# Three graph hops by 26 block products a hop on 4x4 blocks of A, in place of 7 products a hop on 2x2 blocks

### What does this kernel compute?

```python
h = jnp.maximum(_layernorm(x, axis=-1), 0.0)
def _chebyshev(adj, x, order):
    def step(carry, _):
        nxt = jnp.einsum('ij,bjc->bic', adj, carry)
        return (nxt, nxt)
    _, xs = lax.scan(step, x, None, length=order)
    return jnp.moveaxis(xs, 0, -1)
parts = [x_1[..., None], _chebyshev(adj0, x_1, 3), _chebyshev(adj1, x_1, 3)]   # x_1 = h, adj0 = adj1 = adj
y_1 = jnp.einsum('bnik,iok->bno', jnp.concatenate(parts, axis=3), weight_1)
return x + y_1
```

### What was edited?

A hop becomes 26 products on 4x4 blocks of A (512 x 512) and 4x2 of U. A product is now 2 steps of the same size, so there are 156 steps in all. Each entry of `PRODUCTS` lists signed blocks of A, of U, and of the result. When the next product's results agree, the product stays in PSUM and the next adds to it (`carried`, `targets`). Sums of U are changed in place from one product to the next (`right_sums`). Left sums of up to six blocks are made by GpSimd, and beyond three loads also by VectorE (`add_left_late`). In the first hop the raw left panel, and from the second product on the raw right side, is copied to PSUM by ScalarE, and VectorE reads it there for the lo part. There are 5 raw slots, where 6 were, and the ring holds 8 right sides, where it held 12. All terms Y of a unit now go to fixed places.

```diff
-QB = NB // 2
+QB = NB // 4
 PRODUCTS = [
-    (((1, 1),), 0, ((1, 0), (0, 0)), -1, {(0, 0): 1, (1, 0): 1}),
...
+    ((43,), (31, 41), (31, 41)),
+    ((43, -34), (32, 41), (42, -31)),
+    ((23, 34, -31, -33), (32,), (-31, -32)),
+    ((13, 32, 43, -33), (31, -32), (-31,)),
+    ((23,), (21, 31), (21, 22, 31, 32)),
+    ((32, -23), (21, 31, -32), (22, 31, 32)),
+    ((32,), (22, 32, -21, -31), (22, 32)),
+    ((21, 41, -14), (12, 22), (11, 12, 21, 22)),
+    ((11, 13, -21, -41), (11,), (11, 12)),
+    ((12, -21, -41), (12, 22, -11), (11, 12, 21)),
+    ((12,), (11, 21, -12, -22), (11, 21)),
+    ((14,), (12, 22, 41), (11, 21, 42)),
+    ((22, 42, -12, -23), (21,), (21,)),
+    ((13,), (31, -11), (11, 31)),
+    ((14, -24, -41), (22, 42), (41, 42, -21, -22)),
+    ((24, 44, -14, -43), (41,), (41, 42)),
+    ((24, 42, -14), (22, 42, -41), (41, 42, -21)),
+    ((42,), (21, 41, -22, -42), (41, -21)),
+    ((41,), (11, 22, 42), (12, 41, -21)),
+    ((11, 41, -12, -31), (12, -11), (12,)),
+    ((34,), (32, 42), (32, 42)),
+    ((14, 44, -34, -42), (42, -41), (42,)),
+    ((13, 31), (11, -32), (31, -12)),
+    ((31,), (32, -12), (-12, -32)),
+    ((14, -41), (12, 22, 42), (12, 22, -42)),
+    ((14, 22, -21, -24, -32, -41), (22,), (22,)),
 ]
-RAW = 6
+RAW = 5
-RING = 12
+RING = 8
+def carried(r):
+    if r + 1 == NP:
+        return False
+    here, after = signs(PRODUCTS[r][2]), signs(PRODUCTS[r + 1][2])
+    apart = minus(here, after)
+    return len(apart) < len(here) and all(abs(f) == 1 for f in apart.values())
+def targets(r):
+    here = signs(PRODUCTS[r][2])
+    return minus(here, signs(PRODUCTS[r + 1][2])) if carried(r) else here
+def late_adds(t):
+    return min(max(loads(t) - 3, 0), 2)
+def early_adds(t):
+    return loads(t) - 1 - late_adds(t)
+        def left_by_psum(t):
+            return 0 < t < NP * SP
+        def right_by_psum(k):
+            return k >= QB
@@ gpsimd
-            def sum_left(t):
...
+            def add_left(t):
+                into = a_raw[:, raw_slot(t, 0), :]
+                for i in range(1, early_adds(t) + 1):
...
+                    wait_raw(pool, t, i)
+                    nc.gpsimd.tensor_tensor(into, into, a_raw[:, raw_slot(t, i), :],
+                                            ALU.add if lefts(t)[i] > 0 else ALU.subtract).then_inc(a_added, 1)
+            def add_right(k):
...
+                into = r_sum[:, r_sum_slot(k), :]
+                for i, (one, two, sign) in enumerate(R_SUMS[r]):
...
+                            pool.wait_ge(r_hi_ready, older + 1)
...
+                    first, second = (home(hop, b, row) if b else into for b in (one, two))
+                    nc.gpsimd.tensor_tensor(into, first, second, ALU.add if sign > 0 else ALU.subtract
+                                            ).then_inc(r_added, 1)
@@ tensor, step
+                        more = r > 0 and carried(r - 1)
+                        nc.tensor.matmul(bank, hi, u_lo, start=j == 0 and not more, stop=False, skip_group_check=more)
+                        nc.tensor.matmul(bank, hi, u_hi, start=False, stop=False, skip_group_check=more)
+                        last = nc.tensor.matmul(bank, lo, u_hi, start=False, stop=j == QB - 1, skip_group_check=more)
@@ scalar, left_hi and right_hi
+                if left_by_psum(t):
...
+                    nc.scalar.activation(ps_left, raw, ACT.Copy)
...
+                if right_by_psum(k):
...
+                    nc.scalar.activation(ps_right[k % 2][:], right_side(k), ACT.Copy)
@@ vector
+            def add_left_late(t):
+                into = a_raw[:, raw_slot(t, 0), :]
+                for i in range(early_adds(t) + 1, loads(t)):
...
+                    wait_raw(dve, t, i)
+                    nc.vector.tensor_tensor(into, into, a_raw[:, raw_slot(t, i), :],
+                                            ALU.add if lefts(t)[i] > 0 else ALU.subtract).then_inc(a_added_late, 1)
             def gather(e):
...
-                for q in into:
+                for b in into:
...
             for t in range(STEPS):
-                if t >= 2:
-                    gather(t - 2)
+                if t:
+                    gather(2 * t - 1)
                 if t + 1 < STEPS:
                     left_lo(t + 1)
+                gather(2 * t)
                 for k in prepared_at(t):
                     right_lo(k)
+                if t + 2 < STEPS:
+                    add_left_late(t + 2)
```

More of the change, by code:

```diff
@@ L34 @@
 TOTAL = HOPS * NP
[L35 to L41, removed]
+SP = 2
+STEPS = TOTAL * SP
+BLOCKS = [31, 41, 42, 32, 21, 22, 12, 11]
 LK = 4 * 2 * P
-RAW = 6
+RAW = 5
 XIN = 4
@@ L48 @@
 WARM = 40
-RING = 12
[L52 to L68, removed]
-def loads(t):
-    return len(terms(t)[0]) if t < NP * QB else 1
+RING = 8
+EARLY = {18 + 2 * k: k for k in range(QB)}
@@ new lines, in signs, with minus @@
+def signs(blocks):
+    return {abs(b): 1 if b > 0 else -1 for b in blocks}
+def minus(one, other):
+    out = {b: one.get(b, 0) - other.get(b, 0) for b in {**one, **other}}
+    return {b: out[b] for b in sorted(out) if out[b]}
+def carried(r):
[7 more added lines that the diff above has]
+    return minus(here, signs(PRODUCTS[r + 1][2])) if carried(r) else here
@@ new lines, in right_sums @@
+def right_sums():
+    plans, sums = [], None
+    for r, (_, blocks, _) in enumerate(PRODUCTS):
+        if len(blocks) == 1:
+            plans.append([])
+            continue
+        want = signs(blocks)
+        best = [(blocks[0], abs(blocks[1]), want[abs(blocks[1])])]
+        best += [(0, abs(b), want[abs(b)]) for b in blocks[2:]]
+        if sums is not None and r > 1:
+            plus = minus(want, sums)
+            if len(plus) < len(best) and all(abs(f) == 1 for f in plus.values()):
+                best = [(0, b, f) for b, f in plus.items()]
+            turned = minus(want, {b: -f for b, f in sums.items()})
+            first = [b for b, f in turned.items() if f > 0]
+            if first and len(turned) < len(best) and all(abs(f) == 1 for f in turned.values()):
+                best = [(first[0], 0, -1)] + [(0, b, f) for b, f in turned.items() if b != first[0]]
+        plans.append(best)
+        sums = want
+    return plans
@@ new lines, with lefts @@
+R_SUMS = right_sums()
+FIRST = {b: min(r for r in range(NP) if b in targets(r)) for b in BLOCKS}
+FINAL = {b: max(r for r in range(NP) if b in targets(r)) for b in BLOCKS}
+LAST_READ = {b: max(r for r in range(NP)
+                    if PRODUCTS[r][1] == (b,) or any(b in (one, two) for one, two, _ in R_SUMS[r])) for b in BLOCKS}
+def lefts(t):
+    return PRODUCTS[t // SP % NP][0]
+def loads(t):
+    return len(lefts(t)) if t < NP * SP else 1
+def late_adds(t):
+    return min(max(loads(t) - 3, 0), 2)
@@ L76, in raw_before, with early_before, late_before @@
+def early_adds(t):
+    return loads(t) - 1 - late_adds(t)
 def raw_before(t):
     return sum(loads(i) for i in range(t))
+def early_before(t):
+    return sum(early_adds(i) for i in range(t))
+def late_before(t):
+    return sum(late_adds(i) for i in range(t))
 def raw_slots():
     slots, held, last = [], [], {}
+    free = [1, 2, 3, 4, 0]
     for t in range(STEPS):
         for i in range(loads(t)):
-            k = len(slots)
-            first = raw_before(NP * QB)
-            slot = (k + 4) % RAW if k < first else (k - first) % (RAW - 1)
+            among = range(RAW if t < NP * SP else RAW - 1)
+            slot = min((v for v in among if last.get(v) != (t, 0)), key=lambda v: free[v])
@@ L90, in raw_slots @@
             held.append(last.get(slot))
             slots.append(slot)
-            last[slot] = (t, i, k)
+            last[slot] = (t, i)
+            free[slot] = 10 + t - 2 + 0.25 * i if i else 10 + t + (1 if loads(t) > 1 else 0)
     return slots, held
@@ L97 @@
 RAW_COUNT = [RAW_SLOT[:k + 1].count(RAW_SLOT[k]) for k in range(len(RAW_SLOT))]
-def l_sums_before(t):
-    return sum(loads(i) == 2 for i in range(t))
+SUMMED = [r for r, p in enumerate(PRODUCTS) if len(p[0]) > 1]
 def kept_before(t, slot):
[L106 to L118, removed]
@@ L121, in r_sum_older @@
[L121 to L125, removed]
-def prepared_at(t):
[L130 to L155, removed]
+    return sum(loads(i) > 1 and RAW_SLOT[raw_before(i)] == slot for i in range(t))
@@ new lines, in r_adds_before, with y_plan @@
+def r_adds_before(k):
+    n, j = divmod(k, QB)
+    each = [len(R_SUMS[i % NP]) for i in range(n + 1)]
+    return QB * sum(each[:n]) + j * each[n]
+def prepared_at(t):
+    n, h = divmod(t, SP)
+    return [QB * (n + 1) + 2 * h + i for i in range(2) if n + 1 < TOTAL]
+def y_plan():
+    plan = {}
+    for hop in range(1, HOPS):
+        for b in sorted(BLOCKS, key=lambda b: FIRST[b]):
+            t = SP * (NP * (hop - 1) + LAST_READ[b] + 1)
+            while t in plan:
+                t += 1
+            plan[t] = (hop, b)
+    return plan
@@ new lines, with x_plan @@
+Y_PLAN = y_plan()
+def x_plan():
```

(284 more changed lines are left out.)

166 lines of the change are left out of this document (45 added, 121 removed), and 6 rows, old and new, of the table PRODUCTS.

### What does the profiler show before the change?

The page is one execution under the profiler, slowest core; times in us unless marked ns, Lnnn a source line. Parts: engine busy times, 40 slices in busy tenths (PEclk is TensorE's granted clock), DMA queues, the critical chain, the costliest instruction groups (busy, mean ns, idle before and its releaser), DMA issues.

```text
span 1036.3 us, 12599 instructions
## 1 busy us (share of the span) xinstructions
PE 1026.9 (99%) x4584; PEld 847.6 (82%) x4584; DVE 653.6 (63%) x1002; ACT 363.3 (35%) x603; POOL 368.7 (36%) x231
## 2 busy tenths in 40 slices
PE   9999999999999999999999999999999999999998
PEld 7877888878888888888888888888888888888887
DVE  6888567998778667556555455664665555555542
ACT  6999623323232332223322332233222322323221
POOL 3354116797466357201312013445611223312110
PEclk9999999999999999999999999999999999999999
DMA  5768736878997558722234222647523436434331
GB/s 181 248 229 302 264 135 232 296 284 286 345 308 258 212 174 315 273 94 90 101 102 180 86 100 79 241 168 295 192 102 119 146 102 221 135 122 153 142 112 71
DMA packets 62188, 194.21 MB, mean 187 GB/s; under 512 B 6448, under 2 KB 6448, under 8 KB 59824
## 3 DMA queue, kind: packets, MB, share of 16 engines
q1 hardware_dynamic: 51760, 164.06, 45.5%
q10 hardware_dynamic: 10368, 29.36, 7.4%
HBM read 145.16 MB, written 48.23 MB: 187 GB/s over the span
## 4 chain that ended last, share of the span: by engine, by line
PE 89%; ACT 3%; POOL 2%; issue 2%; DMA 2%; DVE 2%; SPq 0%; POOLq 0%; ACTq 0%; DVEq 0%
PE ps_proj L538 14%; PE ps_proj L540 14%; PE ps_proj L539 14%; PE ps_turn L538 13%; PE ps_turn L539 13%; PE ps_turn L540 13%; PE ps_proj L512 2%; PE ps_proj L514 2%; PE ps_proj L513 2%; DMA a_raw<-panels 1%; ACT a_raw L606 1%; POOL r_sum L460 1%; PE ps_turn L495 1%; PE ps_proj L568 1%; DVE a_lo L727 1%
## 5 line engine op out<-in xcount | busy, mean ns | idle before, releaser
L626 ACT ACTIVATE a_hi<-a_raw 128x1024 fp32r<-128x1024 f32 x168 | 178.4, 1062 | 637.9 <-PE ps_proj L540 310.1
L727 DVE TENSOR_TENSOR a_lo<-a_raw,a_hi 128x1024 fp32r<-128x1024 f32 x168 | 241.8, 1439 | 224.2 <-ACT a_hi L626 224.2
L460 POOL TENSOR_TENSOR r_sum<-u_blocks 128x512 f32<-128x512 f32 x120 | 180.6, 1514 | 425.7 <-DVE r_ring L732 425.7
L538 PE MATMUL ps_turn<-r_ring,a_hi 128*128 128x512 f32 x672 | 261.4, 389 | 0.0
L539 PE MATMUL ps_turn<-r_ring,a_hi 128*128 128x512 f32 x672 | 261.4, 389 | 0.0
L540 PE MATMUL ps_turn<-r_ring,a_lo 128*128 128x512 f32 x672 | 261.4, 389 | 0.0
L538 PE MATMUL ps_proj<-r_ring,a_hi 128*128 128x512 f32 x656 | 255.4, 389 | 0.7 <-DVE a_lo L727 0.7
L540 PE MATMUL ps_proj<-r_ring,a_lo 128*128 128x512 f32 x656 | 255.2, 389 | 0.0
L539 PE MATMUL ps_proj<-r_ring,a_hi 128*128 128x512 f32 x656 | 255.2, 389 | 0.0
L540 PEld LDWEIGHTS ps_turn<-r_ring,a_lo 128*128 128x128 f32 x672 | 126.2, 188 | 26.2
L538 PEld LDWEIGHTS ps_turn<-r_ring,a_hi 128*128 128x128 f32 x672 | 126.2, 188 | 26.2
(11 more groups left out here) (52 smaller groups left out, 590.4 us busy)
## 6 DMA issues: line engine op xcount, KB each, us to landing
a_raw<-panels SPq DMA_DIRECT2D x128, 512.0 KB, 5.0
a_raw<-a_sums SPq DMA_DIRECT2D x80, 512.0 KB, 3.2
a_sums<-a_raw ACTq DMA_DIRECT2D x40, 512.0 KB, 5.0
u_blocks<-y_spill SPq DMA_DIRECT2D x18, 1024.0 KB, 7.2
y_spill<-a_raw SPq DMA_DIRECT2D x32, 512.0 KB, 3.0
a_raw<-x_units SPq DMA_DIRECT2D x48, 256.0 KB, 3.7
out<-u_blocks ACTq DMA_DIRECT2D x32, 256.0 KB, 2.0
x_more<-x_units SPq DMA_DIRECT2D x8, 256.0 KB, 3.7
```

The costliest lines, as they stand in the source:

```text
L460: nc.gpsimd.tensor_tensor(r_sum[:, r_sum_slot(j), :], home(n // NP, used[0], blk), home(n // NP, used[1], blk), ALU.add if sign > 0 else A ...
L538: nc.tensor.matmul(bank[:], hi, u_lo, start=jb == 0, stop=False)
L626: nc.scalar.activation(a_hi[:, t % 2, :], a_raw[:, raw_slot(t, 0), :], ACT.Copy).then_inc(a_hi_ready, 1)
L727: nc.vector.tensor_tensor(a_lo[:, t % 2, :], a_raw[:, raw_slot(t, 0), :], a_hi[:, t % 2, :].bitcast(F32), ALU.subtract).then_inc(a_ready, 1)
```

### How long did it take before?

| | before |
|---|---|
| median time | 1036.36 us |
| the profiled execution's own time | 1038.29 us |
| its span in the profile | 1036.3 us |
| TensorE (PE) busy | 1026.9 us, 99% |
| VectorE (DVE) busy | 653.6 us, 63% |
| ScalarE (ACT) busy | 363.3 us, 35% |
| GpSimd (POOL) busy | 368.7 us, 36% |
| mean granted TensorE clock | 1.0 of full speed |
| DMA | 194.21 MB, mean 187 GB/s |
| share of PE in the chain that ended last | 89% |

### What happened to the run time?

Change in run time: +3.7%.

The changed kernel takes 1073.24 us (median of four runs, 1072.0 to 1078.76) against 1036.27 us: a ratio of 1.0374, with a 95% interval of 1.0336 to 1.0413. It is slower by 37 us, where 998 us had been forecast.

What follows compares the result with a forecast made beforehand. TensorE was taken to bound the kernel: 971 us after removing 288 matmuls, plus 24 us of first-hop waits and 3 us in hops two and three, made 998 us, between 978 and 1032 us.

Steps and rivals of the forecast that it cites:

- The floor: Whole kernel: 288 fewer matmuls take 65 us off 1036.4 us, giving 971 us if everything else hid.
- 3 us of loss: Hops two and three: VectorE about 240 of 282 us filled, products with two targets reach 11 us; 3 us added.
- The loads of work: First hop, 282 us: GpSimd 299 us of panel additions and right sums, VectorE some 263 us, ScalarE below that.
- The step that failed: First hop: GpSimd's heavy products, about 16.7 against 10.9 us of matmuls, leave TensorE 24 us of waits.
- The slower way that the forecast named: First hop: slots freed late, 16 steps in series at 11.7 instead of 5.43 us, 1071 us; slower 0.09.

### Why was the prediction wrong?

The main cause: with five slots for raw panels, a step of the first hop that sums four or more panels can load some of them only after an addition has emptied a slot. Landing and addition then run in series: from one such step to the next 12 to 13 us where four-panel steps follow each other, against 5.4 us of matmuls. The first hop took 395 us in place of 283, and the 16 steps with four or more panels lost 81 of these 112 us. To make room for more slots, two blocks of U were put into one place. With that alone and still five slots the kernel took 1074.7 us, with two more slots 1009.4 us, with four more 1004.6 us. The landings of panels fell with it from 33% of the first hop's chain of work to 14% and 2.5%.

- **The floor was right.** The forecast took 65 us off for 288 matmuls of 0.226 us and so had 971 us if all else hid. Hops two and three ran their 2496 matmuls in 566 us with no gap; the forecast had allowed 3 us of loss there, and there was about 1.
- **The loads of work were about right.** The forecast gave GpSimd 299 us in the first hop; it was busy for 273, since a panel addition took 2.40 and not 2.66 us, and a sum of right sides 1.36 and not 1.51 us. VectorE came to 246 us against 263. Neither was full in the 395 us.
- **The step that failed** is the sentence "With about 5 us of lead, I reckon that this leaves TensorE 24 us of waits in the first hop." That term charged GpSimd's work beyond a lead, and charged nothing for a load that waits for its slot. But in the slot plan ten of the 16 steps with four or more panels load a panel into a slot that their own additions empty, and there the lead is gone. The measured term is 112 us: 80 of waits and 32 of matmuls at a lower clock. The kernel before had given a hint: GpSimd already waited 94.7 us for panels there, while TensorE waited 0.7 us for left lo parts. In the run that kept all additions and loaded one panel a step, the first hop was 24 us over the 283; that this equals the forecast's 24 us may be chance, for 17 us of it were waits and 7 slow clock.
- **The slower way that the forecast named** was of this kind: slots freed too late, 16 steps in series at 11.7 us, 1071 us in all, under a chance of 0.09. The limit was the right one; the series was another. The forecast added one landing, two GpSimd additions and one late addition; the chain shows two landings, one GpSimd addition and one late addition. The 16 steps took 10.5 us each on average, so they lost 81 us and not 100; another 32 us were lost in the 36 other steps, for which the forecast had added nothing. That the total came within 3 us is luck.
- **The clock was not in the forecast.** It turned 80 us of waits into 112 us lost. It is a consequence: with nine slots the waits are 25 us and the slow matmuls cost 15.
- **Not foreseen and small:** the first stage ends 5 us sooner (the first hop's matmuls start at 112.3 and not 117.6 us), presumably because the terms of a unit all go to fixed places now; that reason was not tested.

On the length of a load, the Trainium skill, page "DMA: Bandwidth & Descriptors", section "Anatomy of one DMA — SWDGE (gpsimd) path", gives each DMA a fixed part of about 2.0 us beside bytes over 436 GB/s. By that a 512 KB load would take an estimated 3.2 us. This trace agrees for the shortest loads in the chain, 3.1 us, though they are issued by SyncE and not by GpSimd; others in the chain took up to 9.8 us.

What stays open is the rest of the first hop with nine slots, 40 us over its matmuls. GpSimd is busy for 86% of it, but the chain of work that ended last goes through VectorE (8% of the whole chain, GpSimd 0%). VectorE's late additions are 10.5% of the first hop's chain, and take 2.20 us where they had taken 1.64. No run shortened them. Nor was another order of the five slots tried, or six slots, with which the same plan has two steps, not ten, that wait for a slot of their own.

### What carries over to other kernels?

Before adding up busy time by engine, write the slot plan out for the heaviest steps and ask of each load which instruction frees its place. If that instruction belongs to the same step or the one before, price the step as landing and work in series, however idle every engine looks. An operation count that falls is worth its price only where the buffers let the new loads run ahead.

### What did the runs show of the hardware?

Waits of TensorE can cost it twice. In the kernel after, the timeline of TensorE around a wait of 5.62 us (start us, us, engine, line, operation):

```profile
169.64 0.79 PE L605 MATMUL ps_proj<-r_ring,a_hi 128*128 128x512 f32 x1 [5.62 <-DVE a_lo L774]
170.23 0.63 PE L606 MATMUL ps_proj<-r_ring,a_hi 128*128 128x512 f32 x1
170.66 0.63 PE L607 MATMUL ps_proj<-r_ring,a_lo 128*128 128x512 f32 x1
...
174.82 0.40 PE L606 MATMUL ps_proj<-r_ring,a_hi 128*128 128x512 f32 x1
175.06 0.39 PE L607 MATMUL ps_proj<-r_ring,a_lo 128*128 128x512 f32 x1
175.28 0.39 PE L605 MATMUL ps_proj<-r_ring,a_hi 128*128 128x512 f32 x1
```

After the wait a matmul starts every 0.43 us, the lower level of 1.2 GHz; from about 174 us every 0.23 us, the level of 2.4 GHz. After a wait of 1.82 us the second came 0.34 us behind the first, and from then on one came every 0.23 us:

```profile
119.76 0.50 PE L605 MATMUL ps_proj<-r_ring,a_hi 128*128 128x512 f32 x1 [1.82 <-DVE a_lo L774]
120.10 0.40 PE L606 MATMUL ps_proj<-r_ring,a_hi 128*128 128x512 f32 x1
120.33 0.40 PE L607 MATMUL ps_proj<-r_ring,a_lo 128*128 128x512 f32 x1
```

The Trainium skill, page "TensorE: Matmul & The Clock Gate", section "HAM oscillation — how this bites in real kernels", describes matmuls slowed in this way by waits for DMA; this trace agrees, with a granted clock of 0.90 over the first hop.

The late additions of VectorE, with both operands in SBUF, took 1.64 us in the changed kernel, where GpSimd was busy for 69% of the first hop, and 2.20 us with nine slots, where it was busy for 86%. In the changed kernel the five of them that met no operation of GpSimd took 1.2 us each, the 13 others 1.2 to 2.9 us. (In the run with one load a step they took 1.61 us at 81%, but there an addition read one tile twice.) The group by line, with nine slots:

```profile
L779 DVE TENSOR_TENSOR a_raw<-a_raw 128x1024 f32<-128x1024 f32 x18 | 39.7, 2203 | 0.1
```

The additions out of PSUM stayed at 0.68 us in both. The Trainium skill, page "SBUF — State Buffer", section "SBUF: two separate sides", says that a VectorE operation with two SBUF inputs and a GpSimd operation that reads SBUF share a port pair as an exclusive lock; these rows agree with it.
